# Row-tiled transposes in phases of two chunks, and half of the row clipping on ScalarE, in an attention and mixture-of-experts kernel

## The chip, the cores and the metric

The kernel runs on one core of a Trainium2 chip. The metric is device time in microseconds, from the first to the last instruction of one launch with what lies around it; lower is better.

## What is computed

A layer norm, then causal attention with relu scores and a distance factor, and beside it an expert mixture with low-rank adapters. All is f32, with b = 4, n = 2048, D = 256, 16 heads of 16.

```python
xn = _layernorm(x)
q, k, val = proj(Wq), proj(Wk), proj(Wv)                     # 16 heads of 16
R_hat = (1 + exp(v)) / (1 + exp(v - w * abs(i - j)))          # per head
scores = relu(q @ k.T) * R_hat
attn = softmax(where(causal, -inf, scores) / sqrt(hd))
ctx = attn @ val
y = x + ctx @ Wo + bo + ffn(xn)
```

## The kernel before, in words

The first stage (`ffn_and_projections`, up to about 1645 us) does the expert mixture and the projections; q and k are split in three bf16 parts so that one matmul over 128 rows gives f32 scores. The change touches only the second stage, `attention`.

There the work is cut into 64 units (one head of one batch element). A unit has 16 tiles of 128 queries, in four groups q = 0 to 3 of four tiles r = 0 to 3; tile t = 4q + r has t + 1 blocks of 128 keys, 136 blocks in all. Groups are paired, (3, 0) and then (2, 1): two halves of a unit. Of each tile:

- PE computes scores in slots of up to 1024 keys (`scores`, L927) into one of two PSUM slots; slot s waits until VectorE has done slot s - 2.
- VectorE multiplies a slot with the distance factor, writes it to `rows` and keeps the row maximum (`scale`, L863); after a tile's last slot it clips the row at 0 and subtracts the maximum (`less_max`, L872), in one instruction.
- GpSimd masks the diagonal block (L795), tile by tile in order.
- PE transposes blocks (L941). A chunk is four blocks, one for each r, which fill one PSUM bank of 512 columns; 17 chunks to a half, 34 to a unit, 2176 in all. Three banks (4 to 6) are handed out in turn, in a list named `ring`, to chunks and to some smaller items (the fold, the context and projections).
- ScalarE takes the exponential of a bank into `probs` (L802).
- PE multiplies these with the values (`output`, L953) on four strips of 32 columns of its array, all accumulating in PSUM bank 7. At the end of a half ScalarE copies this bank out (`accumulated`, L814); PE's `output` of the next batch waits for that copy (`o_done`). At the end of a unit PE folds the strips (L961), ScalarE reads the fold (L822, L823), VectorE normalises. In 12 of the units a finished batch element's context is transposed and projected between chunks (L968, L979).

All queues are written out by hand, in order. PE's loop runs over the chunks: transposes of chunk c, the score slots planned for it, and every eighth chunk a batch of eight outputs, with score slots between them. The f32 transposes and most scores use the whole array; outputs, and the scores among them, use column strips. `LEAD` says how many blocks of scores may run ahead of the outputs. ScalarE's loop has the exponential of chunk c and then what falls due (the copy at the end of a half one chunk after its batch of outputs, the fold's reads four chunks after).

Of the kernel before, what the change touches and what calls it, by code (L numbers as in the profile page):

```python
# [10 lines left out]
P = 128  # L11
# [558 lines left out]
NTB = 3  # L570
NPROB = 12
NTOP = 32


def attention(nc, q_parts, k_parts, v_dram, y_dram, table, wo, ident, unit0, out):

    ctx = ExitStack()
    with ctx:  # L578
# [12 lines left out]
        top = sb("row_max", [P, NTOP])  # L591
        unused = sb("unused", [P, NTOP])
        probs = [sb(f"probs{i}", [P, CHUNK]) for i in range(NPROB)]
        o_parts = [sb(f"o_parts{i}", [P, NQ, P]) for i in range(2)]
# [17 lines left out]
        row_done, diag_done = sem("row_done"), sem("diag_done")  # L612
        t_psum, t_read = sem("t_psum"), sem("t_read")
        pv_done, o_done = sem("pv_done"), sem("o_done")
        inv_done, normed = sem("inv_done"), sem("normed")
# [24 lines left out]
        last_of_half = {(u, half): c for c, (u, half, blocks) in enumerate(chunks)}  # L640
        ends_tile = lambda s: s + 1 == NS or slots[s + 1][0] != slots[s][0]
        key_blocks = [0]
        for n, k0, kn in slots:
# [13 lines left out]
        output_at = {k: c for c, ks in batch_after.items() for k in ks}  # L657
        evac_after, fold_after, ctx_after, proj_after = {}, {}, {}, {}
        for u in range(NU):
            for half in range(2):  # L660
                c = output_at[last_of_half[u, half]]
                evac_after.setdefault(min(c + LAG_E, NC - 1), []).append((u, half))
            fold_after.setdefault(min(c + LAG_F, NC - 1), []).append(u)
        evacs_before = {c: sum(output_at[last_of_half[u, half]] < c for u in range(NU) for half in range(2)) for c in batch_after}
        for b in range(B):
            for g in range(GB):
                c = first_chunk[H * (b + 1) + 3 * g + 2] if b + 1 < B else NC
                for d in range(DT):
                    ctx_after.setdefault(min(c + 3 + 8 * d, NC - 1), []).append((b, g, d))
                for half in range(2):  # L670
                    proj_after.setdefault(min(c + 19 + 8 * half, NC - 1), []).append((b, g, half))

        made, made_at = 0, {}
        def next_slots(c, progress):
# [4 lines left out]
            return range(first, made)  # L679
        slots_first, slots_after, slots_between = next_slots(-1, 0), {}, {}  # L680
        outputs = 0
        for c in range(NC):
            slots_after[c] = next_slots(c, QUAD * (T_SHARE * (c + 1) + (1 - T_SHARE) * outputs))
            for k in batch_after.get(c, ()):
                outputs += 1
                if k % 2 and k != batch_after[c][-1]:
                    slots_between[k] = next_slots(c, QUAD * (T_SHARE * (c + 1) + (1 - T_SHARE) * outputs))
            made_at[c] = made
# [88 lines left out]
        @block.gpsimd  # L777
        def _(pool):
            for i in range(2):
                nc.gpsimd.memset(vx[i][:], 0.0).then_inc(const_step, 1)  # L780
            pool.wait_ge(const_step, 2)
            for i in range(2):
                nc.gpsimd.memset(vx[i][:, :, HD:HD + 1], 1.0).then_inc(consts, 1)
            pool.wait_ge(consts, 2)
            for n, (u, q, r) in enumerate(tiles):
                b, h, t = u // H, u % H, QUAD * q + r
                if n % QT == 0:
                    if h == 0:
# [5 lines left out]
                pool.wait_ge(row_done, n + 1)  # L794
                nc.gpsimd.affine_select(out=diag, in_=diag, compare_op=ALU.is_ge, fill=MASKED, base=0,  # L795
                                        pattern=[[-1, P]], channel_multiplier=1).then_inc(diag_done, 1)

        @block.scalar
        def _(act_e):
# [3 lines left out]

            def exponent(c):
                if c >= NPROB:
                    act_e.wait_ge(pv_done, c - NPROB + 1)
                read("chunk", c, probs[c % NPROB][:], bank_of("chunk", c), ACT.Exp, SM_SCALE)

# [40 lines left out]
        def _(dve):  # L849
            def scale(s):  # L850
# [4 lines left out]
                if row_free(s) > freed[s]:  # L855
                    dve.wait_ge(t_psum, ring_at["chunk", row_free(s)] + 1)
                if k0:
# [9 lines left out]
            def less_max(s):  # L867
                n, k0, kn = slots[s]
                u, q, r = tiles[n]
                row = rows[q][:, r, 0:k0 + kn]  # L870
                dve.wait_ge(scaled, s + 1)
                nc.vector.tensor_scalar(row, row, 0.0, top[:, s % NTOP:s % NTOP + 1], ALU.max, ALU.subtract).then_inc(row_done, 1)  # L872
# [38 lines left out]
        def _(pe):  # L911
            mm = nc.tensor.matmul
            pe.wait_ge(consts, 2)

            def scores(s, strips=1):
                n, k0, kn = slots[s]
# [3 lines left out]
                if s >= 2:  # L920
                    pe.wait_ge(scaled, s - 1)
                w = P // strips
                for i, k in enumerate(range(k0, k0 + kn, G)):
                    wd = min(G, k0 + kn - k)
                    for a in range(0, P, w):
                        at = (QUAD * q + r) * P + a
                        last = mm(ps[a:a + w, 2 * (s % 2) + i, 0:wd], qx[u % 2][:, at:at + w], kx[u % 2][:, k:k + wd], start=True, stop=True)  # L927
                last.then_inc(s_psum, 1)

            def transposed(c):  # L930
                u, half, blocks = chunks[c]
                for q in sorted({q for q, r, k in blocks}):
                    n = tile_at[u, q, QUAD - 1]
                    if blocks[0][2] == 0:
                        pe.wait_ge(row_done, n + 1)
                    if blocks[-1][2] >= QUAD * q:
                        pe.wait_ge(diag_done, n + 1)
                wait_for_bank(pe, "chunk", c)
                for q, r, k in blocks:
                    at = strip(q, r) * P  # L940
                    last = nc.tensor.transpose(bank_of("chunk", c)[:, at:at + P], rows[q][:, r, k * P:(k + 1) * P], ident[:])  # L941
                last.then_inc(t_psum, 1)

            def output(c):
# [3 lines left out]
                if c == min(batch_after[output_at[c]]) and evacs_before[output_at[c]]:  # L948
                    pe.wait_ge(o_done, evacs_before[output_at[c]])
                pe.wait_ge(t_read, read_count["chunk", c])  # L950
                for q, r, k in blocks:
                    a = strip(q, r)
                    last = mm(ps[a * QW:(a + 1) * QW, ACC, q * P:(q + 1) * P], vx[u % 2][:, k, :], probs[c % NPROB][:, a * P:(a + 1) * P],  # L953
                              start=(k == 0 and q >= NH), stop=(k == QUAD * q + r), skip_group_check=(q < NH))
# [96 lines left out]
```

## Time and profile before

| | us |
|---|---|
| median of 3 runs | 3847.53 (3847.06 to 3847.59) |
| the profiled execution | 3848.17 |
| its span, first to last instruction | 3846.4 |
| PE busy in the span | 3742.8 |
| VectorE busy | 2786.6 |
| ScalarE busy | 1637.7 |
| GpSimd busy | 843.2 |

Busy time is the time in which an engine has an instruction open. Matmuls are pipelined: each is open for some 0.27 us, while the next starts after a fraction of that, so the distance of starts says what one costs. PEld is the weight load of the stationary operand, which overlaps matmuls. The attention stage runs from about 1645 us to the end.

### The profile page before, as it was taken

How to read it: one execution, taken by the hardware profiler on the slowest of the kernel's cores; microseconds unless marked ns; L12 is line 12 of the kernel's file. 1: busy time of each engine (PE TensorE's matmuls, PEld its weight loads, DVE VectorE, ACT ScalarE, POOL GpSimd, SP SyncE). 2: the span in 40 equal slices, each digit the busy share in tenths (PEclk: the TensorE clock that was granted, in tenths of full speed). 3: DMA queues.
4: the chain of work that ended last, by engine and by line, in shares of the span. 5: the costliest groups of instructions: out<-in, count | busy, mean ns of one | idle time of the engine just before them, and what ended most of it. 6: DMA issues, size and time to landing. Idle time of an engine off the chain costs nothing. (4 is left out here: it accounts for less than half of the span.)

```text
span 3846.4 us, 91300 instructions
## 1 busy us (share of the span) xinstructions
PE 3742.8 (97%) x36049; PEld 2621.6 (68%) x36049; DVE 2786.6 (72%) x5593; ACT 1637.7 (43%) x3138; POOL 843.2 (22%) x1486
## 2 busy tenths in 40 slices
PE   7999999999999999989999999999999999999999
PEld 3555555555555555568887788888888888788887
DVE  4444444444444444189999999999999999999996
ACT  3222222222222222046555555555555556555554
POOL 1333333333333333311111111111111111111110
PEclk9999999999999999989999999999999999999999
DMA  3111110111101110232222222223222223222221
GB/s 103 33 33 33 33 33 27 33 33 33 33 27 33 33 33 21 56 107 66 66 67 63 63 60 79 78 75 97 59 72 78 72 74 93 59 73 79 78 75 39
DMA packets 111180, 221.30 MB, mean 58 GB/s; under 512 B 8160, under 2 KB 85472, under 8 KB 102624
## 3 DMA queue, kind: packets, MB, share of 16 engines
q1 hardware_dynamic: 110816, 216.19, 19.2%
q8 instruction: 259, 4.24, 0.5%
q14 instruction: 105, 0.86, 0.1%
HBM read 165.70 MB, written 50.47 MB: 56 GB/s over the span
## 5 line engine op out<-in xcount | busy, mean ns | idle before, releaser
L802 ACT ACTIVATE probs<-ps_attn 128x512 f32<-128x512 f32 x2176 | 1183.8, 599 | 891.0 <-PE ps_attn L941 880.6
L941 PE MATMUL ps_attn<-ident,rows 128*128 128x128 f32 x8704 | 1165.1, 275 | 0.5
L941 PEld LDWEIGHTS ps_attn<-ident,rows 128*128 128x128 f32 x8704 | 986.6, 141 | 174.1 <-issue 59.4
L872 DVE TENSOR_SCALAR rows<-rows,row_max 128x1664 f32<-128x1664 f32 (+15 forms) x1024 | 801.4, 783 | 0.0
L795 POOL TENSOR_SCALAR_AFFINE_SELECT rows<-rows 128x128 f32<-128x128 f32 x1024 | 299.9, 293 | 1838.0 <-DVE rows L872 1838.0
L441 DVE TENSOR_TENSOR act<-ps,silu_w 128x512 f32<-128x512 f32 x256 | 175.2, 689 | 641.8 <-POOL silu_w L238 641.8
L953 PE MATMUL ps_attn<-probs,vx 128*32 128x128 f32 x17408 | 596.0, 274 | 0.0
L238 POOL TENSOR_TENSOR silu_w<-silu,weightT 128x512 f32<-128x512 f32 x256 | 338.5, 1322 | 1068.0 <-ACT silu L312 1067.2
L953 PEld LDWEIGHTS ps_attn<-probs,vx 128*32 128x32 f32 x17408 | 467.4, 110 | 116.6 <-issue 70.0
L863 DVE CUSTOM_DVE_ANT_0 rows<-ps_attn,early 128x1024 f32<-128x1024 f32 (+7 forms) x512 | 504.7, 986 | 29.9 <-PE ps_attn L927 24.1
L863 DVE CUSTOM_DVE_ANT_0 rows<-ps_attn,factor 128x1024 f32<-128x1024 f32 (+7 forms) x512 | 504.4, 985 | 17.4 <-PE ps_attn L927 12.0
L312 ACT ACTIVATE silu<-ps 128x512 f32<-128x512 f32 x256 | 152.8, 597 | 650.0 <-PE ps L518 501.9
L927 PE MATMUL ps_attn<-early 128*32 128x512 bf16 (+7 forms) x2273 | 367.1, 352 | 41.3 <-DVE row_max L863 33.2
L927 PE MATMUL ps_attn<-kx,qx 128*32 128x512 bf16 (+6 forms) x2288 | 361.3, 344 | 31.5 <-DVE row_max L863 31.4
L518 PE MATMUL ps<-loraT,b_sb 128*128 128x512 f32 x512 | 261.8, 593 | 0.0
L517 PE MATMUL ps<-xnT,wg_sb 128*128 128x512 f32 x512 | 242.6, 596 | 6.5 <-DVE b_sb L431 6.5
L522 PE MATMUL ps<-loraT,b_sb 128*128 128x512 f32 x512 | 240.8, 593 | 1.2 <-DVE act L441 1.2
L517 PE MATMUL ps<-xnT,wu_sb 128*128 128x512 f32 x512 | 240.6, 592 | 0.0
L539 PE MATMUL ps<-wd_sb,both 128*128 128x256 f32 x1024 | 231.5, 379 | 0.0
L531 PE MATMUL ps<-act,a_sb 128*128 128x512 f32 x512 | 222.3, 592 | 0.0
L539 PEld LDWEIGHTS ps<-wd_sb,both 128*128 128x128 f32 x1024 | 194.6, 190 | 33.3 <-issue 7.6
L863 DVE CUSTOM_DVE_ANT_0 rows<-ps_attn,factor,row_max 128x640 f32<-128x640 f32 (+7 forms) x256 | 208.0, 813 | 5.3 <-PE ps_attn L927 2.7
(105 smaller groups left out, 2981.0 us busy)
## 6 DMA issues: line engine op xcount, KB each, us to landing
early<-table SPq DMA_DIRECT2D x32, 1024.0 KB, 19.2
factor<-table SPq DMA_DIRECT2D x32, 1024.0 KB, 19.2
q_parts<-early SPq DMA_DIRECT2D x96, 128.0 KB
k_parts<-early SPq DMA_DIRECT2D x96, 128.0 KB
early<-q_parts SPq DMA_DIRECT2D x32, 384.0 KB
early<-k_parts SPq DMA_DIRECT2D x64, 192.0 KB
qx<-q_parts SPq DMA_DIRECT2D x32, 384.0 KB
kx<-k_parts SPq DMA_DIRECT2D x64, 192.0 KB
```

The lines of the kernel that those rows point to most:

```text
L238: nc.gpsimd.tensor_tensor(silu_w[:, n % 3, :], silu[:, n % 3, :], weightT[i][:, s, :], ALU.mult).then_inc(silu_w_done, 1)
L517: mm(out, w[:, d, cols], xnT[i][:, d, :], start=(d == 0), stop=False)
L518: last = mm(out, b[:, cols], loraT[i][:, 0, a, :], start=False, stop=True)
L522: last = mm(out, b[:, cols], loraT[i][:, 1, a, :], start=False, stop=True, skip_group_check=True)
L539: mm(out, both[:, f, tile], wd_sb[:, f, :], start=(f == 0), stop=False)
L795: nc.gpsimd.affine_select(out=diag, in_=diag, compare_op=ALU.is_ge, fill=MASKED, base=0, pattern=[[-1, P]], channel_multiplier=1).then_inc ...
L802: nc.scalar.activation(dst, src, func, scale=scale).then_inc(t_read, 1)
L863: nc.vector.tensor_tensor_reduce(out=rows[q][:, r, k0:k0 + kn], in0=ps[:, 2 * (s % 2):2 * (s % 2) + 2, :].rearrange("p a b -> p (a b)")[:, ...
L872: nc.vector.tensor_scalar(row, row, 0.0, top[:, s % NTOP:s % NTOP + 1], ALU.max, ALU.subtract).then_inc(row_done, 1)
L927: last = mm(ps[a:a + w, 2 * (s % 2) + i, 0:wd], qx[u % 2][:, at:at + w], kx[u % 2][:, k:k + wd], start=True, stop=True)
L941: last = nc.tensor.transpose(bank_of("chunk", c)[:, at:at + P], rows[q][:, r, k * P:(k + 1) * P], ident[:])
L953: last = mm(ps[a * QW:(a + 1) * QW, ACC, q * P:(q + 1) * P], vx[u % 2][:, k, :], probs[c % NPROB][:, a * P:(a + 1) * P], start=(k == 0 and ...
```

## The change

In neutral terms, four things:

- The transposes are cut in two by rows: 64 queries to each, with a 64x64 corner of the identity. A pair j of chunks (2j, 2j + 1) is transposed together, 16 transposes; the upper halves of all eight blocks go to one bank of the ring and the lower halves to the next. `probs` holds pairs; the exponential still takes one bank of 512 columns, two for a pair; outputs read their 128 columns as two pieces of 64.
- Outputs come in batches of two chunks after each pair's transposes, and all score slots stand ahead of these outputs, on column strips. Evacuation, fold, context and projection move to the ends of pairs. `LEAD` goes from 84 to 92.
- Clipping and subtraction of groups 0 and 1 move from VectorE to ScalarE, as two instructions with a phase between them (Relu, then Identity with the negated maximum as bias), at fixed phases of a unit: Relu after chunks 1, 3, 5, 7 (group 0) and 17, 19, 21, 23 (group 1), Identity two chunks later each. Two small negations a unit prepare the bias.
- GpSimd's mask and PE's transposes of those groups wait for ScalarE's `clipped` instead of VectorE's `row_done`.

```diff
-        BATCH, LAG_P, LAG_E, LAG_F = 8, 2, 1, 4
-        LEAD, T_SHARE = 84, 0.625
+        BATCH, LAG_P, LAG_E, LAG_F = 2, 2, 1, 4
+        LEAD = 92
...
+        for n in by_act:
+            u, q, r = tiles[n]
+            c = first_chunk[u] + (1, 17)[q] + 2 * r
+            relu_after[c] = n
+            less_after[c + 2] = n
...
-                evac_after.setdefault(min(c + LAG_E, NC - 1), []).append((u, half))
-            fold_after.setdefault(min(c + LAG_F, NC - 1), []).append(u)
+                evac_after.setdefault(min((c + LAG_E) | 1, NC - 1), []).append((u, half))
+            fold_after.setdefault(boundary(c + LAG_F), []).append(u)
...
         for c in range(NC):
-            ring.append(("chunk", c))
+            if c % 2:
+                ring += [("half", (c // 2, h)) for h in range(2)]
...
+            def negate(n):
+                s = slot_of[n]
+                act_e.wait_ge(scaled, s + QUAD)
+                nc.scalar.activation(less_top[:, (clipped_at[n] - 1) // QUAD % 2, :], top[:, s % NTOP:s % NTOP + QUAD], ACT.Copy, scale=-1.0).then_inc(negated, 1)
+
+            def relu(n):
+                u, q, r = tiles[n]
+                row = rows[q][:, r, 0:(QUAD * q + r + 1) * P]
+                act_e.wait_ge(scaled, slot_of[n] + 1)
+                nc.scalar.activation(row, row, ACT.Relu).then_inc(relu_done, 1)
+
+            def less_max(n):
...
+                act_e.wait_ge(negated, i // QUAD + 1)
+                act_e.wait_ge(relu_done, i + 1)
+                nc.scalar.activation(row, row, ACT.Identity, bias=less_top[:, i // QUAD % 2, r:r + 1]).then_inc(clipped, 1)
...
-            for c in range(NC):
-                exponent(c)
+            for c in range(1, NC, 2):
+                for h in range(2):
+                    exponent(c // 2, h)
                 if c == NC - 1:
                     break
+                if c in less_after:
+                    less_max(less_after[c])
+                if c in relu_after:
+                    n = relu_after[c]
+                    if tiles[n][2] == 0:
+                        negate(n)
+                    relu(n)
                 for u, half in evac_after.get(c, ()):
                     accumulated(u, half)
...
+            def transposed(j):
+                for c in (2 * j, 2 * j + 1):
+                    wait_for_rows(c)
+                for h in range(2):
+                    wait_for_bank(pe, "half", (j, h))
+                last = {}
+                for c in (2 * j, 2 * j + 1):
+                    u, half, blocks = chunks[c]
+                    for q, r, k in blocks:
+                        at = (QUAD * (c % 2) + strip(q, r)) * HALF
+                        for h, own in enumerate((slice(0, HALF), slice(HALF, P))):
+                            last[h] = nc.tensor.transpose(bank_of("half", (j, h))[:, at:at + HALF], rows[q][own, r, k * P:(k + 1) * P], ident[own, own])
...
             for c in range(NC):
-                transposed(c)
-                for s in slots_after[c]:
-                    scores(s)
+                if c % 2:
+                    transposed(c // 2)
                 for k in batch_after.get(c, ()):
+                    for s in slots_between[k]:
+                        scores(s)
                     output(k)
-                    for s in slots_between.get(k, ()):
-                        scores(s, strips=QUAD)
```

## Rows read from the trace of the kernel before

**Rows 1.** The page's busy times: us, share of the span, instructions

```profile
PE 3742.8 (97%) x36049; PEld 2621.6 (68%) x36049; DVE 2786.6 (72%) x5593; ACT 1637.7 (43%) x3138; POOL 843.2 (22%) x1486
```

**Rows 2.** Busy time by stretch: five units of attention, 2598.86 to 2763.91

```profile
core 0: us, PE busy (x) PEld busy (x) DVE busy (x) ACT busy (x) POOL busy (x), PEclk, DMA share, GB/s
2598.86:2763.91 165.05, 159.50 (x2405) 131.51 (x2404) 162.36 (x333) 98.20 (x192) 25.11 (x85) 1.00 0.32 84
```

**Rows 3.** Timeline of VectorE: start us, us, instruction; a unit with projection

```profile
2796.78 1.28 DVE L872 TENSOR_SCALAR rows<-rows,row_max 128x2048 f32<-128x2048 f32 x1
...
2833.72 1.28 DVE L872 TENSOR_SCALAR rows<-rows,row_max 128x2048 f32<-128x2048 f32 x1
```

**Rows 4.** Waits of the same five units: total us, times, longest us

```profile
ACT probs L802 <- PE ps_attn L941: 69.2, 54, 4.1
PEld ps_attn L927 <- DVE row_max L863: 8.8, 15, 1.0
```

**Rows 5.** Timeline of PE, merged runs; the last row, of the page, is one matmul

```profile
2804.78 1.04 PE L941 MATMUL ps_attn<-ident,rows 128*128 128x128 f32 x8
...
2805.75 0.64 PE L953 MATMUL ps_attn<-probs,vx 128*32 128x128 f32 x16
...
2806.81 0.61 PE L927 MATMUL ps_attn<-early 128*32 128x512 bf16 x8
...
2815.11 1.49 PE L953 MATMUL ps_attn<-probs,vx 128*32 128x128 f32 x48
...
2816.53 0.66 PE L941 MATMUL ps_attn<-ident,rows 128*128 128x128 f32 x4
...
2826.56 1.47 PE L941 MATMUL ps_attn<-ident,rows 128*128 128x128 f32 x12
...
L953 PE MATMUL ps_attn<-probs,vx 128*32 128x128 f32 x17408 | 596.0, 274 | 0.0
```

**Rows 6.** Timeline of weight loads: one; the next, merged with a third

```profile
2818.54 0.14 PEld L941 LDWEIGHTS ps_attn<-ident,rows 128*128 128x128 f32 x1
...
2818.61 0.25 PEld L941 LDWEIGHTS ps_attn<-ident,rows 128*128 128x128 f32 x2
```

**Rows 7.** Timeline of ScalarE: exponentials in a row; one that waited

```profile
2802.76 2.07 ACT L802 ACTIVATE probs<-ps_attn 128x512 f32<-128x512 f32 x4 [0.39 <-PE ps_attn L941]
...
2817.28 0.60 ACT L802 ACTIVATE probs<-ps_attn 128x512 f32<-128x512 f32 x1 [2.31 <-PE ps_attn L941]
```

**Rows 8.** ScalarE's lines by shape: busy us, mean ns | idle before

```profile
L814 ACT ACTIVATE o_parts<-ps_attn 128x256 f32<-128x256 f32 x128 | 48.5, 379 | 1.3 <-PE ps_attn L953 1.3
...
L265 ACT ACTIVATE std<-mean_var,eps_col 128x4 f32<-128x4 f32 x16 | 4.8, 297 | 422.6 <-DVE mean_var L335 422.6
L274 ACT ACTIVATE edl<-dlogit 128x4 f32<-128x4 f32 x16 | 3.3, 205 | 0.2
...
L259 ACT ACTIVATE both<-both 128x256 f32<-128x256 f32 x1 | 0.4, 416 | 0.7 <-DVE both L324 0.7
```

**Rows 9.** VectorE's clips by shape, 1780 to 3846: largest and smallest of the eight

```profile
L872 DVE TENSOR_SCALAR rows<-rows,row_max 128x1024 f32<-128x1024 f32 x61 | 45.7, 748 | 0.0
...
L872 DVE TENSOR_SCALAR rows<-rows,row_max 128x128 f32<-128x128 f32 x60 | 17.0, 283 | 0.0
```

**Rows 10.** Timeline: a row maximum is read out, the weight load that waits starts

```profile
2801.48 0.08 DVE L863 DVE_READ_ACCUMULATOR2_ANT row_max<- 128x1 f32 x1
...
2801.61 0.11 PEld L927 LDWEIGHTS ps_attn<-early 128*128 128x128 bf16 x2 [0.16 <-DVE row_max L863]
```

**Rows 11.** Busy time by stretch, columns as in rows 2; PEclk is the granted clock

```profile
1650.00:1660.00 10.00, 5.01 (x11) 0.63 (x10) 9.98 (x16) 0.00 (x0) 0.88 (x3) 0.50 0.41 137
...
1670.00:1680.00 10.00, 10.00 (x141) 8.45 (x139) 10.00 (x21) 6.60 (x14) 1.46 (x5) 1.00 0.35 116
...
3820.00:3830.00 10.00, 8.44 (x44) 7.53 (x43) 2.06 (x4) 3.58 (x8) 0.00 (x0) 0.83 0.01 2
```

More of the change, by code:

```diff
@@ L591, in attention @@
         top = sb("row_max", [P, NTOP])
-        unused = sb("unused", [P, NTOP])
-        probs = [sb(f"probs{i}", [P, CHUNK]) for i in range(NPROB)]
+        less_top = sb("less_top", [P, 2, QUAD])
+        probs = [sb(f"probs{i}", [P, 2, CHUNK]) for i in range(NPAIR)]
         o_parts = [sb(f"o_parts{i}", [P, NQ, P]) for i in range(2)]
@@ L641, in attention @@
         ends_tile = lambda s: s + 1 == NS or slots[s + 1][0] != slots[s][0]
+        ACT_QUADS = (0, 1)
+        by_act = [n for n, (u, q, r) in enumerate(tiles) if q in ACT_QUADS]
+        clipped_at = {n: i + 1 for i, n in enumerate(by_act)}
+        row_done_at = {n: i + 1 for i, n in enumerate(n for n in range(len(tiles)) if n not in clipped_at)}
+        slot_of = {n: s for s, (n, k0, kn) in enumerate(slots)}
+        relu_after, less_after = {}, {}
+        for n in by_act:
[3 more added lines that the diff above has]
+            less_after[c + 2] = n
         key_blocks = [0]
@@ L793, in _ @@
                 diag = rows[q][:, r, t * P:(t + 1) * P]
[L794 removed]
+                if n in clipped_at:
+                    pool.wait_ge(clipped, clipped_at[n])
+                else:
+                    pool.wait_ge(row_done, row_done_at[n])
                 nc.gpsimd.affine_select(out=diag, in_=diag, compare_op=ALU.is_ge, fill=MASKED, base=0,
@@ L802, in read, with exponent @@
                 nc.scalar.activation(dst, src, func, scale=scale).then_inc(t_read, 1)
[L804 to L807, printed above, removed]
+            def exponent(j, h):
+                if j >= NPAIR:
+                    act_e.wait_ge(pv_done, 2 * (j - NPAIR) + 2)
+                read("half", (j, h), probs[j % NPAIR][:, h, :], bank_of("half", (j, h)), ACT.Exp, SM_SCALE)
+            def negate(n):
[8 more added lines that the diff above has]
+            def less_max(n):
+                u, q, r = tiles[n]
+                i = clipped_at[n] - 1
+                row = rows[q][:, r, 0:(QUAD * q + r + 1) * P]
+                act_e.wait_ge(negated, i // QUAD + 1)
+                act_e.wait_ge(relu_done, i + 1)
+                nc.scalar.activation(row, row, ACT.Identity, bias=less_top[:, i // QUAD % 2, r:r + 1]).then_inc(clipped, 1)
             def accumulated(u, half):
@@ L855, in scale @@
                 if row_free(s) > freed[s]:
-                    dve.wait_ge(t_psum, ring_at["chunk", row_free(s)] + 1)
+                    dve.wait_ge(t_psum, ring_at["half", (row_free(s) // 2, 1)] + 1)
                 if k0:
@@ L913, in _, with scores @@
             pe.wait_ge(consts, 2)
-            def scores(s, strips=1):
+            def scores(s):
                 n, k0, kn = slots[s]
@@ L921, in scores, with wait_for_rows @@
                     pe.wait_ge(scaled, s - 1)
-                w = P // strips
                 for i, k in enumerate(range(k0, k0 + kn, G)):
                     wd = min(G, k0 + kn - k)
-                    for a in range(0, P, w):
+                    for a in range(0, P, QW):
                         at = (QUAD * q + r) * P + a
-                        last = mm(ps[a:a + w, 2 * (s % 2) + i, 0:wd], qx[u % 2][:, at:at + w], kx[u % 2][:, k:k + wd], start=True, stop=True)
+                        last = mm(ps[a:a + QW, 2 * (s % 2) + i, 0:wd], qx[u % 2][:, at:at + QW], kx[u % 2][:, k:k + wd], start=True, stop=True)
                 last.then_inc(s_psum, 1)
-            def transposed(c):
+            def wait_for_rows(c):
                 u, half, blocks = chunks[c]
@@ L933, in transposed, with probs_of @@
                     n = tile_at[u, q, QUAD - 1]
-                    if blocks[0][2] == 0:
-                        pe.wait_ge(row_done, n + 1)
+                    if blocks[0][2] == 0 and n in clipped_at:
+                        pe.wait_ge(clipped, clipped_at[n])
+                    elif blocks[0][2] == 0:
+                        pe.wait_ge(row_done, row_done_at[n])
                     if blocks[-1][2] >= QUAD * q:
                         pe.wait_ge(diag_done, n + 1)
[L938 to L942, printed above, removed]
+            def transposed(j):
[10 more added lines that the diff above has]
+                            last[h] = nc.tensor.transpose(bank_of("half", (j, h))[:, at:at + HALF], rows[q][own, r, k * P:(k + 1) * P], ident[own, own])
+                        if c % 2 and (q, r, k) == blocks[-1]:
+                            last[0].then_inc(t_psum, 1)
+                            last[1].then_inc(t_psum, 1)
+            def probs_of(c, a):
+                at = (QUAD * (c % 2) + a) * HALF
+                return probs[c // 2 % NPAIR][:, :, at:at + HALF]
             def output(c):
@@ L949, in output @@
                     pe.wait_ge(o_done, evacs_before[output_at[c]])
-                pe.wait_ge(t_read, read_count["chunk", c])
+                pe.wait_ge(t_read, read_count["half", (c // 2, 1)])
                 for q, r, k in blocks:
                     a = strip(q, r)
-                    last = mm(ps[a * QW:(a + 1) * QW, ACC, q * P:(q + 1) * P], vx[u % 2][:, k, :], probs[c % NPROB][:, a * P:(a + 1) * P],
+                    last = mm(ps[a * QW:(a + 1) * QW, ACC, q * P:(q + 1) * P].rearrange("p (h c) -> p h c", h=2), vx[u % 2][:, k, :], probs_of(c, a),
                               start=(k == 0 and q >= NH), stop=(k == QUAD * q + r), skip_group_check=(q < NH))
```

17 lines of the change are left out of this document (10 added, 7 removed).

## The prediction

> **What bounds the kernel now.** I read the busy page first: PE is at 97% and everything else far below [rows 1], but that is a mean over two stages. In five units of the attention stage, 165.05 us, VectorE is busy as long as PE, 162.36 against 159.50 us, and ScalarE 98.20 [rows 2]. A unit (one head of one batch element) thus takes 33.0 us, of which VectorE works 32.5.
>
> Which of the two leads? The units in which a projection is interleaved decide it: the start-to-start time of a 2048-wide row clip there is 2833.72 - 2796.78 = 36.94 us [rows 3], 3.9 more than the usual 33.0, and the projection is almost wholly PE's. So PE is the bound, with VectorE close behind: PE's weight loads wait 8.8 us in five units for VectorE's row maxima [rows 4]. PE's own sum for a unit, from the timeline [rows 5]: a transpose costs (1.47 - 1.04)/4 = 0.108 us, 136 of them 14.7; the output of a chunk (1.49 - 0.64)/4 = 0.21, 34 of them 7.2; scores 0.216 per 512 columns, 7.3 for the 17,408 columns; 0.4 for the fold; mode changes, below, 0.9; with 1.8 of waits for VectorE about 32.3 of the 33.0. ScalarE waits for transposes 69.2 us in these five units [rows 4]: it has 14 us a unit to spare, on average.
>
> **The change, part by part.**
>
> **Transposes.** Each 128x128 block becomes two, of 64 rows each, whose moving operand is a 64-wide identity. A block costs 0.108 now because 128 f32 columns move. With 64 they need half, 0.054. The weight load, hidden now, then comes to the front: where a short matmul stood ahead, two loads of 128 f32 columns started at 2818.54 and 2818.61 [rows 6], 0.06 apart. What no row shows is whether the loads of two halves run side by side. If so, a block costs 0.061; if they queue, 16 loads a phase cost 0.98 us where 8 transposes now cost 0.86, and the halving gains nothing. The nearest row is the output's: its matmuls on four column strips take 0.21 us for eight records of 128 f32 columns [rows 5], so parts of the array do work at once. I take 0.061 and keep 0.122 for the range.
> The Trainium skill has rules for either side: "TensorEngine Tiling (Array Packing)", Key Properties, says that tiles run weight loads and matmuls in parallel; "TensorE: Matmul & The Clock Gate", LDWEIGHTS, says that a load's time goes by its columns and not by its rows, and gives columns / 1.2 GHz, an estimate of 107 ns here. The trace has 0.06 for such a load, so the figure doesn't hold here; by it and with loads in a queue a phase's transposes would be 1.7 us and the kernel near 5,150 us.
>
> **Phases of two chunks.** Outputs now come in batches of eight chunks, then in batches of two: 17 changes to column strips and back in a unit, not 4.25. Outputs start 0.20 after the last transpose's start (2805.75 after 2804.78 + 1.04 - 0.27), not 0.108, and a transpose 0.20 after the last output's start, not about 0.09 [rows 5]: 0.2 a pair, +2.6 us a unit. PE's sum would be 8.3 + 7.2 + 7.3 + 3.6 + 0.4 = 26.8.
>
> **VectorE** loses eight clips a unit, from 17.0 to 45.7 us per 60 [rows 9], a straight line: 8 x 31.35/60 = 4.2 us, leaving about 28.3.
>
> **ScalarE** gets for each of these eight tiles a Relu over the row and an Identity with a per-partition bias, and two short negations. No SBUF-to-SBUF row of this stage exists; the nearest, from the start of the program, are 205 ns for 4 columns, 416 for 256 and 297 with a bias column for 4 [rows 8]: 0.202 + 0.00084 per column, 0.09 more for the bias. Four exponentials in a row take 2.07 us [rows 7], so one follows another after 0.49 and 0.11 is overlapped. I take the same overlap: Relu 0.20 (128 columns) to 0.95 (1024), Identity 0.29 to 1.04; without it each is 0.11 longer. In all 10.1 us a unit on an engine that worked 19.6: 29.7, still under 33. The averages therefore promise a gain. They don't decide, because of the order.
>
> **The order in the queues.** The three PSUM banks let transposes of pair j+1 start when the first half of pair j has been read. So PE can be less than a pair ahead of ScalarE, and ScalarE's extra work, which stands in ten of 17 phases of a unit, can't be spread over the other seven. A phase lasts as long as its slowest engine. Three limits:
> - PE: 0.43 (seven starts of transposes) + 0.16 + scores + 0.37 (output, 0.64 - 0.27) + 0.20 = 1.16 + scores, the 0.16 being the last transpose with the mode change, and the scores 0.053 per block [rows 5].
> - Chain: an exponential 0.60, handoff 0.05 (2801.56 to 2801.61) [rows 10], transposes to exponential 0.43 + 0.43 (a chunk of four begun at 2816.53 is read from 2817.28, 0.75; less three starts, 0.43) [rows 5, 7]: 1.51.
> - ScalarE: 0.98 for two exponentials plus what the phase adds.
>
> Eight phases (first chunk at 0, 10, 12, 14, 26, 28, 30, 32 of the unit) go by PE: 8 x 1.16 + 73 blocks of scores x 0.053 = 13.2 us. VectorE's demand is uneven there, but its two slots of buffer cover that.
> Six go by ScalarE alone: at 4 (Identity 256, Relu 384, the fold's reads 0.65) 2.45; at 6 2.0; at 8 1.6; at 16 1.7; at 18 2.45; at 22 (Identity 896, Relu 1024) 2.85. Together 13.05.
> In three, a new wait stands open, and these are the crux:
> - At 2 and at 20 the accumulator bank is copied out by ScalarE, 0.38 [rows 8], and the order puts this copy behind the phase's exponentials, Identity and Relu. The outputs of the same phase wait for it on PE, and behind them stand the next transposes, and behind those ScalarE's next exponential. After the copy ScalarE idles for handoff 0.05, outputs 0.37, change 0.20, transposes and latency 0.86: 1.48. Before, the next batch came seven chunks later, and this wait was hidden. Phase at 2: 0.98 + 0.29 + 0.31 + 0.38 + 1.48 = 3.45; at 20: 0.98 + 0.83 + 0.84 + 0.38 + 1.48 = 4.5.
> - At 24 the last Identity, 1024 columns, makes the row that the next phase's transposes read: 0.98 + 1.15 + 0.05 + 0.86 = 3.05.
> Together 11.0. A unit: 13.2 + 13.05 + 11.0 = 37.2 us against 33.0; 64 units +4.2 each, +269 us. Against the profiled run's 3848.2 (span 3846.4; the median is 3847.5): **4117 us**. First stage, loads and projections stay. GpSimd's masks now wait for ScalarE in the short groups, which are due four chunks later or more: nothing.
>
> **The rivals.**
> - *Loads queue* (the change doesn't do what it says): transposes 0.92, not 0.43. PE phases +0.49 (8 x), three ScalarE phases +0.9 together, three open waits +0.49 each: +6.3 us a unit, **4520**. For it: one load fills its own 0.06. Against: strips overlap. 20%.
> - *The clock falls.* PE will idle for 1 to 3 us in the phases 18 to 24. At 1650 to 1660 us, with PE half idle, the granted clock was 0.50 (1.2 GHz), at 3820 to 3830, with PE busy 8.4 us, 0.83; with PE full, 1.00 [rows 11]. At half speed outputs and transposes of the open waits at 20 and 24 take 1.0 and 0.45 longer, and the PE phase behind them up to 1.5: +2.9 a unit, **4300**. 15%.
> - *The other side: bursts are absorbed.* If the reads of the accumulator cost PE no stop and ScalarE's phases averaged out, the largest sum would rule: ScalarE 29.7, VectorE 28.3, PE 26.8. At 31 us a unit: 3848 - 128 = **3720**. It decides once the three open waits (3.9 us) and over 0.3 of the bursts vanish. For it: all sums are under 33. Against: the wait on the copy is in PE's queue ahead of the outputs, and three banks hold one pair and a half. 9%.
>
> **How the numbers follow.** The forecast, halves side by side at full clock, has 53%; 20, 15 and 9% as above; 3% for no change (a measurement can tell about 0.2%, 8 us). The forecast's own bounds: overlap absent, 18 x 0.11 = +2 us a unit, 4245; shorter handoffs and half of the open waits, 4000. The range takes in the clock and the queue: 4000 to 4530. Faster 0.09, same 0.03, slower 0.88.
>
> **What would show it.** After: ScalarE busy near 30 us a unit, VectorE near 28, PE waiting for ScalarE's copy twice a unit with the longest waits, ScalarE for transposes about 1.4 us behind each copy. Transposes in pairs, one block per 0.06: right; 0.12: the queue. Granted clock below 1.00 through the attention stage: the clock. VectorE busy over 95% of a unit, or PE without waits, would make the whole account wrong.

## The result, and the profile after

The changed kernel takes 4372.8 us (4367.5 to 4379.4, four runs) against 3847.5: a ratio of 1.137, 95% interval 1.135 to 1.139, 525 us slower. The forecast was 4117 in a range from 4000 to 4530, so side and range hold, but the point stands at half of the loss.

The page's busy times answer to [rows 1] (us, share of the span, instructions), and five stretches answer to [rows 2] and [rows 11]. The first is a long stretch of attention; the others are phases of one unit: first chunk 18, 20 and 22.

```profile
PE 3768.4 (86%) x50432; PEld 2339.3 (54%) x50432; DVE 2615.8 (60%) x5081; ACT 2252.3 (52%) x4290; POOL 865.4 (20%) x1486
...
core 0: us, PE busy (x) PEld busy (x) DVE busy (x) ACT busy (x) POOL busy (x), PEclk, DMA share, GB/s
2500.00:3500.00 1000.00, 797.29 (x17043) 547.65 (x17036) 722.24 (x1395) 699.33 (x1344) 129.74 (x406) 0.93 0.21 61
...
2848.53:2850.93 2.40, 1.99 (x48) 1.13 (x40) 2.40 (x6) 2.40 (x5) 0.29 (x1) 1.00 0.62 210
2850.93:2856.24 5.31, 2.22 (x36) 1.66 (x40) 2.06 (x3) 3.04 (x7) 0.29 (x1) 0.73 0.78 212
2856.24:2859.09 2.85, 2.85 (x44) 1.83 (x40) 1.16 (x2) 2.85 (x4) 0.29 (x1) 0.50 0.16 63
```

No engine is full any more: PE is busy for 80% of the long stretch, VectorE 72%, ScalarE 70%. The granted clock, 1.00 in [rows 2], has a mean of 0.93; within the unit it is 1.00, then 0.73, then 0.50 (1.2 GHz). In the middle phase PE was busy 2.22 of 5.31 us.

The waits in 1628 us of attention, as in [rows 4] (total us, times, longest us):

```profile
ACT probs L818 <- PE ps_attn L996: 459.0, 426, 2.8
DVE rows L906 <- PE ps_attn L971: 431.4, 373, 4.3
PE ps_attn L1014 <- ACT o_parts L849: 128.9, 39, 3.5
```

L849 is the copy of the accumulator, L1014 the output: once in each of the 39 units PE stands 3.3 us for the copy. (For the other copy of a unit, in the phase at chunk 2, the profile names no releaser; PE's outputs start 0.1 us after that copy's end, and the wait goes when the copy moves, e1.) ScalarE's own view of the phase at chunk 20, and PE's of the same time:

```profile
2850.93 1.10 ACT L818 ACTIVATE probs<-ps_attn 128x512 f32<-128x512 f32 x2
2851.89 0.97 ACT L842 ACTIVATE rows<-rows,less_top 128x768 f32<-128x768 f32 x1
2852.71 0.98 ACT L834 ACTIVATE rows<-rows 128x896 f32<-128x896 f32 x1
2853.55 0.41 ACT L849 ACTIVATE o_parts<-ps_attn 128x256 f32<-128x256 f32 x1
2856.24 1.09 ACT L818 ACTIVATE probs<-ps_attn 128x512 f32<-128x512 f32 x2 [2.27 <-PE ps_attn L996]
...
2854.02 1.08 PE L1014 MATMUL ps_attn<-probs,vx 128*32 128x128 f32 x16 [3.50 <-ACT o_parts L849]
2855.03 1.12 PE L996 MATMUL ps_attn<-ident,rows 64*128 64x64 f32 x16
```

Two exponentials, Identity, Relu, copy, in that order; then PE's outputs and transposes; then 2.27 us without work for ScalarE, where 1.48 were forecast. The outputs' run lasts 1.08 us here; the same sixteen took 0.64 in [rows 5].

The next table sets the forecast beside what the traces show, phase by phase: the time from one pair's first exponential to the next pair's, mean of 48 units without projection. Phases of the forecast that go by PE are 1.16 + 0.053 per block. The other columns are experiments, below. The last line is the time at half clock.

| phase at chunk | forecast | changed | e1 | e2 | e3 | e4 | e5 |
|---|---|---|---|---|---|---|---|
| 0 | 1.69 | 1.95 | 1.95 | 1.96 | 1.95 | 2.14 | 2.12 |
| 2 | 3.45 | 3.97 | 1.58 | 3.01 | 3.01 | 3.55 | 3.61 |
| 4 | 2.45 | 2.60 | 2.30 | 2.31 | 2.22 | 2.55 | 2.32 |
| 6 | 2.0 | 1.99 | 1.98 | 1.98 | 1.68 | 1.99 | 1.99 |
| 8 | 1.6 | 1.58 | 1.58 | 1.58 | 1.52 | 1.87 | 1.58 |
| 10 | 1.96 | 2.00 | 2.02 | 2.02 | 2.27 | 2.37 | 2.00 |
| 12 | 1.58 | 1.65 | 1.65 | 1.65 | 1.90 | 2.03 | 1.65 |
| 14 | 1.43 | 1.52 | 1.52 | 1.53 | 1.52 | 1.87 | 1.53 |
| 16 | 1.7 | 1.70 | 1.70 | 1.70 | 1.82 | 2.03 | 1.70 |
| 18 | 2.45 | 2.41 | 2.68 | 2.41 | 1.55 | 2.42 | 2.41 |
| 20 | 4.5 | 5.27 | 2.62 | 3.01 | 2.79 | 4.72 | 5.02 |
| 22 | 2.85 | 2.85 | 2.84 | 2.85 | 1.73 | 3.14 | 2.85 |
| 24 | 3.05 | 2.98 | 3.17 | 3.13 | 1.96 | 2.94 | 2.99 |
| 26 | 1.58 | 1.63 | 2.40 | 1.93 | 1.78 | 2.01 | 1.66 |
| 28 | 1.69 | 3.49 | 3.52 | 3.47 | 4.06 | 3.76 | 1.62 |
| 30 | 1.58 | 1.63 | 1.69 | 1.67 | 1.98 | 2.01 | 1.86 |
| 32 | 1.64 | 1.85 | 1.84 | 1.84 | 1.79 | 2.07 | 1.69 |
| unit | 37.2 | 41.07 | 37.05 | 38.04 | 35.53 | 43.46 | 38.60 |
| half clock, us a unit | 0 | 6.54 | 2.99 | 1.99 | 1.42 | 2.35 | 4.76 |

Twelve phases lie within 0.15 us of the forecast. Of the 3.87 us a unit that are missing, 1.8 stand at chunk 28, 0.8 at 20, 0.5 at 2, and 0.5 at 0 and 32 together.

### The profile page after: what moved, and what is told of

Read it like the earlier page. It is cut to its first block, busy times and chain, and to the rows that moved or that the text cites. A ratio compares the mean times of both kernels' runs of the same rounds, so it can differ in the third digit from the quotient of the medians.

```text
span 4365.6 us, 122554 instructions
## 1 busy us (share of the span) xinstructions
PE 3768.4 (86%) x50432; PEld 2339.3 (54%) x50432; DVE 2615.8 (60%) x5081; ACT 2252.3 (52%) x4290; POOL 865.4 (20%) x1486
## 4 chain that ended last, share of the span: by engine, by line
PE 32%; ACT 16%; issue 9%; DVE 5%; DMA 0%; ACTq 0%; DVEq 0%; POOL 0%; POOLq 0%
PE ps_attn L996 13%; PE ps_attn L1014 9%; PE ps_attn L971 9%; ACT probs L818 7%; ACT rows L842 5%; ACT rows L834 4%; DVE rows L906 3%; DVE rows L917 2%; PE ps_attn L1040 1%; PE ps_attn L1029 0%; ACT o_parts L849 0%; PE ps_attn L1022 0%; ACT o_t L857 0%; DMA out<-y 0%; ACT less_top L828 0%
## 5 line engine op out<-in xcount | busy, mean ns | idle before, releaser
L1014 PE MATMUL ps_attn<-probs,vx 128*32 128x128 f32 x17408 | 861.3, 295 | 348.1 <-ACT o_parts L849 212.6
L996 PE MATMUL ps_attn<-ident,rows 64*128 64x64 f32 x17408 | 827.6, 239 | 118.9 <-ACT rows L842 94.7
L996 PEld LDWEIGHTS ps_attn<-ident,rows 64*128 64x128 f32 x17408 | 677.4, 147 | 369.5 <-issue 159.0
L1014 PEld LDWEIGHTS ps_attn<-probs,vx 128*32 128x32 f32 x17408 | 512.2, 118 | 617.8 <-ACT o_parts L849 243.9
L917 DVE TENSOR_SCALAR rows<-rows,row_max 128x1664 f32<-128x1664 f32 (+7 forms) x512 | 542.4, 1059 | 0.0
L971 PE MATMUL ps_attn<-early 128*32 128x512 bf16 (+3 forms) x5120 | 404.7, 377 | 56.6 <-DVE row_max L906 50.1
L971 PE MATMUL ps_attn<-kx,qx 128*32 128x512 bf16 (+3 forms) x5120 | 400.1, 372 | 43.3 <-DVE row_max L906 42.4
L842 ACT ACTIVATE rows<-rows,less_top 128x128 f32<-128x128 f32 (+7 forms) x512 | 404.3, 790 | 0.0
L834 ACT ACTIVATE rows<-rows 128x128 f32<-128x128 f32 (+7 forms) x512 | 353.0, 690 | 0.0
L906 DVE CUSTOM_DVE_ANT_0 rows<-ps_attn,early,row_max 128x640 f32<-128x640 f32 (+7 forms) x256 | 208.9, 816 | 224.8 <-PE ps_attn L971 220.2
```

Source lines behind the costliest of these rows:

```text
L834: nc.scalar.activation(row, row, ACT.Relu).then_inc(relu_done, 1)
L842: nc.scalar.activation(row, row, ACT.Identity, bias=less_top[:, i // QUAD % 2, r:r + 1]).then_inc(clipped, 1)
L906: nc.vector.tensor_tensor_reduce(out=rows[q][:, r, k0:k0 + kn], in0=ps[:, 2 * (s % 2):2 * (s % 2) + 2, :].rearrange("p a b -> p (a b)")[:, ...
L971: last = mm(ps[a:a + QW, 2 * (s % 2) + i, 0:wd], qx[u % 2][:, at:at + QW], kx[u % 2][:, k:k + wd], start=True, stop=True)
L996: last[h] = nc.tensor.transpose(bank_of("half", (j, h))[:, at:at + HALF], rows[q][own, r, k * P:(k + 1) * P], ident[own, own])
L1014: last = mm(ps[a * QW:(a + 1) * QW, ACC, q * P:(q + 1) * P].rearrange("p (h c) -> p h c", h=2), vx[u % 2][:, k, :], probs_of(c, a), start= ...
```

## The experiments

Two theories stood against each other. **A:** the open wait for the copy is the largest single loss, and it lets the clock fall. **B:** ScalarE's bursts idle PE, and the clock falls with or without the copy. A third question came from the table: what stands at chunk 28, where nothing was forecast. The times of e1 to e8 are of one execution each, beside 3846.7 us (e1 to e4) and 3847.8 us (e5 to e8) for the kernel before on the same chip; e9 to e12 have medians and intervals. The base is the changed kernel unless said.

**e1: the copy one phase earlier.**

```diff
-        BATCH, LAG_P, LAG_E, LAG_F = 2, 2, 1, 4
+        BATCH, LAG_P, LAG_E, LAG_F = 2, 2, 0, 4
```

> The accumulator copy stands in the phase of the outputs that end a half, one phase earlier; all else as changed. Theory A (the open wait for the copy costs 3 us a unit, and it is what lets the granted clock fall to 0.5 for 6.5 us a unit): the phases at chunks 2 and 20 shrink from 3.97 and 5.27 us to about 1.75 and 2.65, the one at 18 grows by 0.3, the clock is back near 1.00, 4.8 us a unit less: about 4065 us. Theory B (the clock falls because ScalarE's bursts idle PE, with or without the copy): only 3 us a unit come back, mean clock stays near 0.95: about 4180 us.

Measured: 4103.4 us, 269 less, near A. Phases 2 and 20 fell to 1.58 and 2.62, 18 grew by 0.27. But the clock's mean is 0.974, not 1.00: half clock went from 6.5 to 3.0 us a unit and now lies in the phases at 24 and 26. In the 35 units of 48 where it touched the phase at 26 this took 2.68 us, in the other 13 1.63. So A holds for the wait, and B for a part of the clock.

**e2: the copy in its phase, but ahead of Identity and Relu.**

```diff
                     break
+                for u, half in evac_after.get(c, ()):
+                    accumulated(u, half)
                 if c in less_after:
...
                     relu(n)
-                for u, half in evac_after.get(c, ()):
-                    accumulated(u, half)
```

> The copy stays in its phase but goes ahead of Identity and Relu, so that 1.67 us (chunk 20) and 0.6 us (chunk 2) of them no longer stand between PE and the copy. Theory A: PE's stop at 20 goes from 3.5 to about 1.8 us, phases of about 3.0 (20) and 2.85 (2): 3.4 us a unit less, about 4155 us, and the clock falls less often, if at all. Theory B: the clock as in the changed kernel, some 2.3 us a unit less: about 4225 us.

Measured: 4187.6 us, 185 less, in the middle of the two. The phases at 2 and 20 came to 3.01 each, near A's 2.85 and 3.0, and the clock moved as in e1: 2.0 us a unit at half. At chunk 2, all at full clock, 3.01 is 0.98 + 0.38 and then 1.65 from the copy's end to the next exponential, in the first 0.6 of which ScalarE does Identity and Relu. At 20 the limit is ScalarE itself: 2.89 us in the 40 units at full clock, which its two exponentials, copy, Identity and Relu fill without a gap. In the changed kernel the time from the copy's end to the next exponential is 1.64 at chunk 2 at full clock, and in e5 1.43 at chunk 20, where 1.48 were forecast for both.

**e3: all clips on VectorE.**

```diff
-        ACT_QUADS = (0, 1)
+        ACT_QUADS = ()
```

> All clips stay on VectorE; halves, pairs and queue order as changed. If the copy's wait is the main cost, phases at 2 and 20 are 0.98 + 0.38 + 1.48 = 2.85 each, VectorE's sum is 32.5 a unit again and it idles in the open waits: 34.5 to 36 us a unit, 3945 to 4040 us. If ScalarE's clips are the whole cost, a unit is at the 33 us of before or under it: 3850 us or less.

Measured: 4001.7 us, 371 less and in the range that the copy's wait gives. Without any clip on ScalarE the kernel is still 155 us slower than before: phases 2 and 20 stay near 2.9, and the one at 28 rises to 4.06. The clips are thus not the whole loss.

**e4: blocks transposed whole, phases of two kept.**

```diff
-                        at = (QUAD * (c % 2) + strip(q, r)) * HALF
-                        for h, own in enumerate((slice(0, HALF), slice(HALF, P))):
-                            last[h] = nc.tensor.transpose(bank_of("half", (j, h))[:, at:at + HALF], rows[q][own, r, k * P:(k + 1) * P], ident[own, own])
+                        at, h = strip(q, r) * P, c % 2
+                        last[h] = nc.tensor.transpose(bank_of("half", (j, h))[:, at:at + P], rows[q][:, r, k * P:(k + 1) * P], ident[:])
...
-                at = (QUAD * (c % 2) + a) * HALF
-                return probs[c // 2 % NPAIR][:, :, at:at + HALF]
+                return probs[c // 2 % NPAIR][:, c % 2, a * P:(a + 1) * P]
```

> Blocks are transposed whole (128 rows), a chunk to a bank, all else as changed. If halves side by side are worth what the trace shows (0.061 against 0.108 us a block), transposes take 0.35 us more in eight phases that go by PE and in three open waits, +3.8 us a unit: about 4615 us. If the row tiles gain nothing on the path: 4373 us.

Measured: 4513.1 us, 140 more. The row tiles are worth what was said where PE alone decides: 0.38 us in the phases at 12, 26 and 30, the expected 0.35. The open waits didn't grow as expected: those at 2 and 20 fell by 0.42 and 0.55, for half clock was 2.35 us a unit here and not 6.54. But at full clock too they are no longer than with halves: 3.55 against 3.59 us at chunk 2, 4.41 against 4.47 at chunk 20 (the latter from e5), and at chunk 24 2.92 against 2.98. In e4 a bank holds one chunk and can be read after its four transposes; the two banks of halves are released only with the last block of the pair. So the row tiles gain where PE alone decides, and nothing in an open wait. In the changed kernel's trace a block's two halves do run together: four transposes in a row (two blocks) and six (three), then all sixteen of a pair:

```profile
2862.88 0.34 PE L996 MATMUL ps_attn<-ident,rows 64*128 64x64 f32 x4
...
2862.88 0.40 PE L996 MATMUL ps_attn<-ident,rows 64*128 64x64 f32 x6
...
2862.88 0.72 PE L996 MATMUL ps_attn<-ident,rows 64*128 64x64 f32 x16
```

One block more costs 0.06 us, against 0.108 before [rows 5], and that is the distance of two weight loads in [rows 6]. The two halves of a block start 2 to 4 ns apart, and so do their loads.

**e5: at most two score slots in a phase.**

```diff
-            while made < NS and (key_blocks[made] <= progress + LEAD or c == NC - 1) and (made < 2 or row_free(made - 2) <= c):
+            while made < NS and (c < 0 or c == NC - 1 or made - first < 1) and (key_blocks[made] <= progress + LEAD or c == NC - 1) and (made < 2 or row_free(made - 2) <= c):
```

> The changed kernel with at most two score slots in a phase, so that the four short slots of group 0 no longer stand in one phase (first chunk 28) but in two. If that phase's 3.49 us come from four slots through two PSUM slots, each behind VectorE's queue (1024-wide scale, 2048-wide clip), it falls to 1.9 or so and its neighbours stay: 1.5 us a unit less, about 4275 us. If VectorE is simply late with its sum, the wait moves to the neighbours: 4345 us or more.

Measured: 4211.0 us, 162 less. The phase at 28 fell from 3.49 to 1.62, with 0.2 each given back at 0 and 30; the rest came mainly from the phases at 2, 4 and 20, with less half clock (4.8 us a unit). The timeline of the changed kernel shows what stood there, VectorE's rows first, then PE's:

```profile
2862.71 1.28 DVE L906 CUSTOM_DVE_ANT_0 rows<-ps_attn,factor,row_max 128x1024 f32<-128x1024 f32 x1 [0.40 <-PE ps_attn L971]
...
2864.13 1.28 DVE L917 TENSOR_SCALAR rows<-rows,row_max 128x2048 f32<-128x2048 f32 x1
...
2865.32 0.42 DVE L906 CUSTOM_DVE_ANT_0 rows<-ps_attn,factor 128x256 f32<-128x256 f32 x1
...
2864.40 0.35 PE L971 MATMUL ps_attn<-kx,qx 128*32 128x384 bf16 x4
2865.81 0.40 PE L971 MATMUL ps_attn<-kx,qx 128*32 128x512 bf16 x4 [1.05 <-DVE row_max L906]
...
2867.16 1.09 ACT L818 ACTIVATE probs<-ps_attn 128x512 f32<-128x512 f32 x2 [2.38 <-PE ps_attn L996]
```

The four short slots of group 0 (128 to 512 keys) come in one phase. Slot s waits for VectorE's scale of s - 2, and between these scales stands the clip of the 2048-wide tile, 1.28 us. PE waits for it ahead of an output, and ScalarE 2.38 us behind PE. VectorE was idle 0.40 us just before, and in e5, with the same work for it, most of the time is gone: not its sum, but the order.

**e6: the kernel before, with ScalarE's clips alone.** The code of `negate`, `relu` and `less_max`, their places after the exponentials and the waits on `clipped` were put into the kernel before; transposes, batches of eight and `LEAD` stay.

```diff
+        ACT_QUADS = (0, 1)
...
                 exponent(c)
                 if c == NC - 1:
                     break
+                if c in less_after:
+                    less_max(less_after[c])
+                if c in relu_after:
+                    n = relu_after[c]
+                    if tiles[n][2] == 0:
+                        negate(n)
+                    relu(n)
```

> The kernel before, with only ScalarE's clips of groups 0 and 1 added (whole transposes, one chunk at a time, batches of eight, copy one chunk later as before). If the clips cost mainly through the phases of two, the eight-chunk batch evens the bursts out in part: VectorE's waits (1.8 us a unit) go, some 2 us of bursts come: 3830 to 3900 us. If ScalarE's bursts cost what they cost in the changed kernel (four phases of 2.4 to 3.0 us), 4 us a unit: 4100 us.

Measured: 4230.0 us, 382 more than the kernel before, above both expectations. The larger batch doesn't even the bursts out. Of the 6.1 us a unit that it loses (the same 48 units as in the table), five chunks hold 4.8: from one exponential to the next 0.42 us more at 17, 0.89 at 19, 0.91 at 21, 1.14 at 23, 1.42 at 25, the chunks that a Relu or an Identity of group 1 follows. Half clock, 2.6 us a unit, is part of it. Chunk 26 of one unit (`L841` is Identity there, `L986` the transpose):

```profile
2919.39 1.17 ACT L841 ACTIVATE rows<-rows,less_top 128x1024 f32<-128x1024 f32 x1
...
2920.61 1.12 PE L986 MATMUL ps_attn<-ident,rows 128*128 128x128 f32 x4 [3.65 <-ACT rows L841]
...
2921.82 0.60 ACT L817 ACTIVATE probs<-ps_attn 128x512 f32<-128x512 f32 x1 [1.27 <-PE ps_attn L986]
```

PE stood 3.65 us for the last Identity of the unit, and ScalarE then 1.27 for the transposes behind it, the same loop as in the changed kernel. With e3 the change can be taken apart: ScalarE's clips alone cost 382 us, row tiles, phases of two and the new order without them 155; the sum, 537, is near the 525 of both.

**e7: e1 and e5 together.**

```diff
-        BATCH, LAG_P, LAG_E, LAG_F = 2, 2, 1, 4
+        BATCH, LAG_P, LAG_E, LAG_F = 2, 2, 0, 4
...
-            while made < NS and (key_blocks[made] <= progress + LEAD or c == NC - 1) and (made < 2 or row_free(made - 2) <= c):
+            while made < NS and (c < 0 or c == NC - 1 or made - first < 1) and (key_blocks[made] <= progress + LEAD or c == NC - 1) and (made < 2 or row_free(made - 2) <= c):
```

> Earlier copy and at most two score slots in a phase. The two gains add if they are separate waits: about 4005 us; less is gained if the half clock in the phases after 24 stays, as with the earlier copy alone (mean clock 0.974): up to 4050 us.

Measured: 4075.4 us, above both sums; e1's gain and 28 us of e5's. At 28 the phase took 1.72, but the slots that were moved made the phase at 2 2.50 us long, where e1 had 1.58; half clock was 2.6 us a unit. The gains don't add. In one unit, the phase at 2 has a slot of 1024 keys more than in e1, and the weight loads of its two slots wait 0.29 and 0.57 us for row maxima: slots that are moved meet VectorE's queue elsewhere.

**e8: e7 with group 1's clips spread out.**

```diff
-            c = first_chunk[u] + (1, 17)[q] + 2 * r
-            relu_after[c] = n
-            less_after[c + 2] = n
+            relu_after[first_chunk[u] + ((1, 3, 5, 7), (11, 13, 17, 21))[q][r]] = n
+            less_after[first_chunk[u] + ((3, 5, 7, 9), (13, 15, 19, 23))[q][r]] = n
...
                 if c in less_after:
+                    if tiles[less_after[c]][2] == 0:
+                        negate(less_after[c])
                     less_max(less_after[c])
                 if c in relu_after:
                     n = relu_after[c]
-                    if tiles[n][2] == 0:
-                        negate(n)
                     relu(n)
```

The negation thus moves to just before its group's first Identity.

> As the last, and group 1's Relus and Identities spread over chunks 11 to 23 of a unit instead of 17 to 25, so that no ScalarE phase but one is over 2.2 us and the last Identity is done ahead of chunk 24. If the bursts are what remains, 32.5 to 33 us a unit and the clock near 1.00: 3830 to 3880 us. If the clock falls whatever the bursts, over 3950 us.

Measured: 3926.3 us, 149 under e7, at 34.4 us a unit. The clock is back at 0.993, half clock 0.4 us a unit: with shorter bursts and the last Identity out of the way it hardly falls. The number was missed by some 50 us, for the phases at 2, 4, 12 and 22 still take 2.3 to 2.7.

**e9, e10, e11: slots paced by VectorE's work.** Score slots are released by the time that their scale and clip take on VectorE, in place of their number of blocks; earlier copy in all three. ScalarE clips group 0 (e9), nothing (e10), both groups spread as in e8 (e11); the diff is e9's.

```diff
-        ACT_QUADS = (0, 1)
+        ACT_QUADS = (0,)
...
+        def work_of(s):
+            n, k0, kn = slots[s]
+            work = 0.075 + 0.00105 * kn
+            m = slots[s - 1][0]
+            if s and m != n and m not in clipped_at:
+                work += 0.125 + 0.00052 * P * (QUAD * tiles[m][1] + tiles[m][2] + 1)
+            return work
+        unit_work = sum(work_of(s) for s in range(first_slot[1], first_slot[2]))
...
-            key_blocks.append(key_blocks[-1] + kn // P)
...
+            key_blocks.append(key_blocks[-1] + work_of(s) / unit_work * QUAD * (len(chunks) // NU))
...
-        BATCH, LAG_P, LAG_E, LAG_F = 2, 2, 1, 4
+        BATCH, LAG_P, LAG_E, LAG_F = 2, 2, 0, 4
```

> Earlier copy; score slots released by VectorE's work (scale and clip, from the traces' durations) in place of their number of blocks, so that each phase asks it for the same time; ScalarE clips group 0 alone. If open wait, bursts and slots are the whole loss, the largest sum rules, VectorE's: 28.3 plus group 1's clips 2.6 = 31 us a unit: 3720 to 3780 us, clock near 1.00, faster than before. If something else costs, at or over the 33 us of before: 3850 us or more.

> The same with all clips on VectorE. Its sum is the 32.5 us of before: 3815 to 3840 us, so that row tiles and phases of two alone win little, since VectorE stands right behind PE. If PE's sum (26.8) ruled: 3500 us.

> The same with ScalarE's clips of both groups, spread over more phases. VectorE's sum is lowest (28.3), but ScalarE still has five phases of a unit over 2 us: 33 us a unit, 3840 to 3900 us. Under 3740 us if ScalarE's bursts cost nothing once they are spread.

Measured: e9 3939.4 us, ratio 1.023 (1.021 to 1.025); e10 3836.9, 0.998 (0.997 to 0.999); e11 3947.6, 1.026 (1.025 to 1.028). e10 came as expected: row tiles, phases of two, earlier copy and no clip on ScalarE are barely faster than before, with VectorE as the bound again. A stretch of e10, columns as above:

```profile
2500.00:3500.00 1000.00, 931.87 (x21113) 639.37 (x21110) 967.68 (x1963) 596.90 (x1139) 149.54 (x502) 0.99 0.28 77
```

VectorE is busy 97%, PE 93%; the phase at 28 still takes 2.9 us. e9 and e11 missed their ranges: in e9 the short slots came together again (2.8 and 3.5 us at 28 and 30), in e11 the negation waited 1.0 us a unit for row maxima that were released late (the phase at 12 took 3.8 us).

**e12: e9 with at most two slots in a phase.**

```diff
-            while made < NS and (key_blocks[made] <= progress + LEAD or c == NC - 1) and (made < 2 or row_free(made - 2) <= c):
+            while made < NS and (c < 0 or c == NC - 1 or made - first < 1) and (key_blocks[made] <= progress + LEAD or c == NC - 1) and (made < 2 or row_free(made - 2) <= c):
```

> ScalarE clips group 0 alone, earlier copy, slots released by VectorE's work and besides at most two in a phase. In the paced kernel without that limit the phases at chunks 28 and 30 took 2.8 and 3.5 us; if short slots in a row are the cause, they take about 1.9 each, 2.4 us a unit less: about 3785 us, faster than before. If VectorE's late start is the cause, the time moves to the neighbours: 3900 us or more.

Measured: 3844.8 us, ratio 0.9993 (0.9983 to 1.0002): no difference from before. The two phases fell to 1.78 and 2.01 as said, 95 us in all, but the stated sum was missed by 60 us: the phases at 2, 4, 18 and 22 take 2.3 to 2.7. Some 43 us of the run stand in stops of PE that the last section tells of.

## Why the prediction was right, and where it fell short

- **The range.** Partly luck. The forecast's own bounds were 4000 to 4245, and 4373 lies above them. The range took it in because it reached up to 4520 for loads in a queue, which did not come. The largest missing term, at chunk 28, stood in no rival.
- **Bounds of before, and the averages.** Right: e10 takes the clips back and ends near VectorE's sum.
- **Row tiles.** Right, 0.061 us a block was taken and 0.06 measured; e4 shows 0.38 us a PE phase. The rival of loads in a queue is refuted by the pairs that start together. What the Trainium skill says in "TensorEngine Tiling (Array Packing)", Key Properties, holds here: loads and matmuls of two halves run side by side. The 107 ns that were worked out as an estimate from the Trainium skill, "TensorE: Matmul & The Clock Gate", LDWEIGHTS, don't hold as the price of a load in a row of them: one follows another after 0.06 us, though the record of each is 0.14 long [rows 6].
- **ScalarE's prices.** Right. The Relu of 1024 columns takes 1.05 us and the Identity 1.16, where 0.95 + 0.11 and 1.04 + 0.11 were worked out from rows of 4 and 256 columns [rows 8]; the overlap is as taken, and the six phases that go by ScalarE lie within 0.15 us of the forecast:

```profile
L842 ACT ACTIVATE rows<-rows,less_top 128x1024 f32<-128x1024 f32 x43 | 50.0, 1163 | 0.0
L834 ACT ACTIVATE rows<-rows 128x1024 f32<-128x1024 f32 x43 | 45.3, 1055 | 0.0
```

- **The open waits.** Right in place and mechanism, as e1 and e2 show. Their size was right at full clock: at chunk 2 the 26 units at full clock took 3.59 us where 3.45 were said; at chunk 20 every unit of the changed kernel had half clock, but in e5 three of 48 had not, and they took 4.47 where 4.5 were said (21 units of e4 4.41).
- **"Its two slots of buffer cover that".** Wrong, the largest miss: 1.8 us a unit at chunk 28, 115 us in all. VectorE's work was summed over the unit and not laid out slot by slot. Four short slots in a phase pass two PSUM slots, and each waits for the one before the last and for the long clip in between; e5 took the phase back to 1.62. The phases at 0 and 32, 0.5 together, also wait for VectorE: in one unit, weight loads of scores stand there 0.30 and 0.25 us for its row maxima.
- **The clock.** It stood as a rival with 15% at 4300 us; it came, beside the forecast and not in its place. In some phases the units have full or half clock, so its price can be read directly: at chunk 2 4.41 us against 3.59 (22 of 48 units at half), at chunk 4 2.91 against 2.32 (23). At chunk 20 it is 5.27, every unit at half, against the 4.47 of e5's three. Over a unit that is 0.4 + 0.3 + 0.8 = 1.5 us, some 95 us of the whole, half of what the rival said. It falls behind the open waits and the bursts: 6.5 us a unit of half clock here, 3.0 when the wait for the copy goes (e1), 0.4 when the bursts are shortened too (e8).
- **Absorbed bursts**, the rival of the other side: refuted. Eight-chunk batches don't absorb them either (e6). e10, with no clips on ScalarE and the copy moved, is the only kernel here that is faster than before, by 0.2%.

Together: 4.2 us a unit as forecast, 1.8 at chunk 28, 1.5 of clock, 0.6 of small ones: 8.1, as measured (41.07 against 33.0). The 51 units without projection before the last lose 8.1 us each, the 12 with one 7.7 (44.7 against 37.0), the last one with the end of the kernel 11: with 0.5 lost before the first exponential (1667.2 us against 1666.7) that is the 519 us by which the two profiled executions differ (spans of 4365.6 and 3846.4).

## What to carry to other kernels

An engine's sum says whether a change can win; the order of its queue, with the number of buffers between it and its partners, says whether it does. Write the phases out, take the maximum in each, and look for every wait that a shorter batch leaves without cover: here the wait for a copy that stood behind clips cost 269 us with its clock (e1), more than the 140 that the row tiles gained (e4). Do the same for the engine that is relieved, slot by slot, since short pieces in a row stall on their buffers though its sum is low.

## What was not expected of the hardware

- The granted clock went to 0.50 within attention although PE was never idle for more than 3.5 us at a time and busy for 80% of the stretch; in e1 it fell with no stop of PE above 2.6 us. The three phase rows at the top are the pattern: it fell in a phase with 2.22 us of PE work in 5.31, and stayed low in the next, where PE was busy throughout at half speed.
- In the kernels without the long waits PE sometimes stood for 1 to 3 us waiting for nothing that the profile names, here in the midst of an output, between two column strips; e9, a unit's phase at chunk 22:

```profile
2065.13 0.27 PE L1022 MATMUL ps_attn<-probs,vx 128*32 128x128 f32 x1
...
2067.93 0.44 PE L1022 MATMUL ps_attn<-probs,vx 128*32 128x128 f32 x4 [2.52 <-issue]
```

Stops of over 0.9 us like this one, at chunks 20 to 26, number 24 in e9 (46 us together), 17 in e10 (30) and 24 in e12 (43); some stand in e1, e2, e3, e7, e8 and e11, none in the kernel before or the changed one. The traces' packets of the queue that loads instructions say what they have in common: in e9, e10 and e12 all 65 stops end 1.2 to 1.7 us after such a packet of 16 KB has landed, of which there is one every 6 us or so. The one above landed at 2066.44. Just ahead of that stop the DMA engines were some 90% busy for over 3 us. PE's program has 50432 matmuls and had 36049 [rows 1], and this queue moved 376 packets in e9, 259 before. So late instructions are the likely cause; no run here changes their loading to show it, nor what e10 and e12 would take without these stops.
